# Edge counting placed inside five early matrix products of a four-layer graph network

**Profile.** How to read it: one execution, slowest core, us unless ns; L and a number is a source line. 1 busy time by engine, 2 the same in 40 slices (tenths; PEclk the granted TensorE clock), 3 DMA queues, 4 the chain that set the end, 5 groups by cost and what they waited for, 6 DMA issues and landing times.

```text
span 1331.9 us, 18527 instructions
## 1 busy us (share of the span) xinstructions
PE 1217.2 (91%) x6234; PEld 1062.8 (80%) x6234; DVE 873.6 (66%) x1320; ACT 613.0 (46%) x705; POOL 415.8 (31%) x396
## 2 busy tenths in 40 slices
PE   6789998999999989999988997999899899999896
PEld 3468977667699777676877987997899899999885
DVE  7995625999754269997734535432775688888555
ACT  2244324777633257775332334322333465565431
POOL 3420001889700029895000000000000367777200
PEclk9999998999999989999998978989999899999998
DMA  6327527333055273330421510330455755555240
GB/s 197 116 87 260 165 73 235 96 95 95 0 168 188 78 207 95 95 95 29 153 75 41 166 48 1 110 116 1 133 189 159 246 155 150 160 152 156 65 143 24
DMA packets 51917, 160.36 MB, mean 120 GB/s; under 512 B 6114, under 2 KB 8880, under 8 KB 51728
## 3 DMA queue, kind: packets, MB, share of 16 engines
q1 hardware_dynamic: 41392, 116.57, 29.4%
q0 software_dynamic: 7968, 36.97, 9.3%
q10 hardware_dynamic: 2496, 5.97, 1.2%
HBM read 150.05 MB, written 7.86 MB: 119 GB/s over the span
## 4 chain that ended last, share of the span: by engine, by line
PE 75%; DVE 9%; ACT 4%; DMA 4%; issue 3%; POOL 2%; SPq 1%; ACTq 0%; POOLq 0%; DVEq 0%
PE ps L1396 32%; PE ps L1557 11%; PE ps L1545 6%; PE ps L1701 6%; PE ps L1689 5%; PE ps L1655 4%; PE ps L1456 3%; PE ps L1609 2%; PE ps L1529 2%; DMA G<-hA_rows,src_col 2%; DMA G<-in_L_gnn_query_embs 1%; PE ps L1446 1%; PE ps L1596 1%; DVE G L1094 1%; PE ps L1631 1%
## 5 line engine op out<-in xcount | busy, mean ns | idle before, releaser
L942 DVE TENSOR_TENSOR wlo<-raw,whi 128x1536 fp32r<-128x1536 f32 x108 | 189.4, 1758 | 168.4 <-ACT whi L672 167.7
L672 ACT ACTIVATE whi<-raw 128x1536 fp32r<-128x1536 f32 x108 | 160.4, 1487 | 215.3 <-PE ps L1396 199.6
L1094 DVE TENSOR_TENSOR G<-ps,G 128x768 f32<-128x768 f32 x256 | 241.5, 957 | 22.9 <-ACT ps L788 10.8
L585 POOL TENSOR_TENSOR raw<-G 128x768 f32<-128x768 f32 x128 | 233.2, 1823 | 61.4 <-DVE G L1094 32.5
L788 ACT ACTIVATE ps<-ps 128x768 f32<-128x768 f32 x256 | 203.2, 795 | 61.6 <-PE ps L1545 61.3
L1545 PE MATMUL ps<-R 128*128 128x384 f32 x512 | 205.0, 484 | 12.0 <-DVE G L1094 6.5
L1557 PE MATMUL ps<-raw,cst 128*128 128x384 f32 x512 | 208.0, 490 | 2.7 <-ACT raw L782 1.4
L1396 PE MATMUL ps<-whi,thi 128*128 128x384 f32 x672 | 173.9, 340 | 17.0 <-DVE tlo L956 9.4
L1396 PE MATMUL ps<-whi,tlo 128*128 128x384 f32 x672 | 172.6, 338 | 0.0
L1396 PE MATMUL ps<-wlo,thi 128*128 128x384 f32 x672 | 172.5, 337 | 0.0
L1545 PEld LDWEIGHTS ps<-R 128*128 128x128 f32 x512 | 98.5, 196 | 82.9 <-issue 12.5
(11 more groups left out here) (166 smaller groups left out, 1524.6 us busy)
## 6 DMA issues: line engine op xcount, KB each, us to landing
raw<-in_weights SPq DMA_DIRECT2D x108, 768.0 KB, 4.4
G<-in_L_gnn_query_embs SPq DMA_DIRECT2D x64, 192.0 KB, 4.9
R<-qg_parts SPq DMA_DIRECT2D x32, 192.0 KB, 3.7
R<-hg_parts SPq DMA_DIRECT2D x24, 192.0 KB, 3.0
G<-in_edges POOLq DMA_DIRECT2D x22, 192.0 KB, 3.6
G<-in_edge_attr_T SPq DMA_DIRECT2D x22, 147.0 KB
G<-in_query_T SPq DMA_DIRECT2D x2, 768.0 KB, 5.1
qg_parts<-R ACTq DMA_DIRECT2D x2, 768.0 KB, 7.0
```

The costliest lines, as they stand in the source:

```text
L585: pool.tensor_tensor(psumm[:, s], prod[:, k % 4, 0], prod[:, k % 4, 1], ALU.add).then_inc(sum_done[s], 1)
L672: act.activation(whi[:, p % PIECES], raw[:, p % PIECES], ACT.Copy).then_inc(w_hi, 1)
L942: dve.tensor_tensor(wlo[:, p % PIECES], raw[:, p % PIECES], whi[:, p % PIECES], ALU.subtract).then_inc(w_lo, 1)
L1094: dve.tensor_tensor(two(prod[:, k % 4, a]), slot(k, a), two(qrep[:, s, a]), ALU.mult).then_inc(mul_done[turn_of(k, a)[0]], 1)
```

**Starting point.**

| | us |
|---|---|
| median of three runs | 1329.95 |
| lowest, highest | 1327.63, 1332.42 |
| the profiled execution's own time | 1333.62 |
| its span | 1331.9 |
| TensorE busy | 1217.2 (91%) |
| VectorE busy | 873.6 (66%) |
| ScalarE busy | 613.0 (46%) |
| GpSimd busy | 415.8 (31%) |

**Reference program.**

```python
h = relu(layernorm(x))
# layer 0, first round: products of h with W_rel[0..2] and W_root, means over edges by type
xr  = einsum('ni,rio->rno', h, W_rel)
out = h @ W_root + bias
for r in range(3):
    s = segment_sum(where(etype == r, xr[etype, src], 0), dst)
    c = segment_sum(etype == r, dst)
    out += s / maximum(c, 1)[:, None]
# the gate needs, of the queries alone:
qg = einsum('blf,gf->blg', q, Wg[:, F:]) + bg
# layer 3, one weight for each edge:
ew = sigmoid(relu(edge_attr @ edge_W1 + edge_b1) @ edge_W2 + edge_b2)
```

**Patch.** The order of the work ahead of `root` is new. The x rows are loaded first, normalised and transposed; six edge tiles follow; then `rel0`, `rel1`, `rel2`, `qg0`, `qg1` run in this order, and behind each half piece (12 matmuls) stand two edge tiles: 4 tiles in each of 15 pieces. The weights lie in memory in that order. These five products all use the first half of PSUM, the table of counts three banks of the second half and the logits its fourth bank, two tiles in it at a time. ScalarE and VectorE split each piece of weights two pieces ahead, between tiles. The column sums and transposes of the counts stand between pieces of `root`. Loops over the tiles became written-out code.

```diff
-UNITS = (["qg0", "qg1"]
+UNITS = (["a.rel0", "a.rel1", "a.rel2", "qg0", "qg1"] + ...
-JOBS = (["counts", "qg0", "qg1", "T.a"]
-        + ["a.rel0", "countT", "countrow", "a.rel1", "a.rel2", "a.root", ...
+JOBS = (["T.a", "a.rel0", "a.rel1", "a.rel2", "qg0", "qg1", "counts", "countrow", "countT"]
+        + ["a.root", ...
+EARLY = UNITS[:5]
+BEFORE, PER_PIECE = 6, 4
+def half(j):
+    if j <= ROOT_JOB:
+        return int(JOBS[j] in SECOND)        # counts, countrow, countT
+    return (j - ROOT_JOB) % 2
...
 # ScalarE
+            for n in range(2):
+                attributes(n)
+            norm_std(0)
             columns("a")
+            split_to(0, 0)
+            for n in groups_from(GROUP * 2, BEFORE + PER_PIECE):
+                attributes(n)
+            split_to(0, 2)
...
+            for p in range(PIECES * len(EARLY)):
+                split_to(0, p + PIECES - 1)
+                for n in groups_from(*next_tiles(p)):
+                    attributes(n)            # waits for z_here >= 3 * (n - 1)
+                if p < KB:
+                    act.activation(qhi[:, p], qraw[p // 3][:, p % 3], ACT.Copy).then_inc(q_hi, 1)
+                if p % PIECES == PIECES - 1:
+                    name = EARLY[p // PIECES]
+                    ... split_parts(name, ...) if name[:2] == "qg" else take(name, ...)
...
 # VectorE
+            def edge_tile(e):
+                count_hot(e)
+                if e >= 2 and e % 2:
+                    edge_logit(e - 3)
+                    edge_logit(e - 2)
...
+            for e in range(GROUP):
+                edge_tile(e)
             columns("a")
+            split_to(0, 0)
+            for e in range(GROUP, BEFORE):
+                edge_tile(e)
+            split_to(0, 2)
+            for p in range(PIECES * len(EARLY)):
+                for e in range(PER_PIECE):
+                    if e == PER_PIECE // 2:
+                        split_to(0, p + PIECES - 1)
+                    edge_tile(BEFORE + PER_PIECE * p + e)
+                if p % PIECES == PIECES - 1:
+                    ... split_parts(name, ...) or take(name, ...)
...
 # TensorE
-            for q in range(6):
-                edge_tile(0, q, first=q == 0)
-            with pe.Fori(1, STEPS - 1) as i:
-                for q in range(6):
-                    edge_tile(i, q)
...
-            queries(0)
-            queries(1)
-            turn_rows("a")
+            turn_rows("a")
+            for e in range(BEFORE):
+                edge_tile(e)
+            for n, name in enumerate(EARLY):
+                def between(i, kk, n=n):
+                    for e in range(2):
+                        edge_tile(BEFORE + PER_PIECE * (PIECES * n + i) + 2 * kk + e)
+                open_job(name)
+                ...
+                product(unit(name), name, ..., between)
...
+            def between_root(i, kk):
+                if (i, kk) == (0, 1):
+                    sum_counts()
+                elif (i, kk) == (1, 1):
+                    turn_counts()
```

More of the change, by code:

```diff
@@ L51 @@
 NO_EDGE = -1e30
-UNITS = (["qg0", "qg1"]
-         + [f"{l}.{w}" for l in "ab" for w in ("rel0", "rel1", "rel2", "root", "hg", "al1", "al2")]
+UNITS = (["a.rel0", "a.rel1", "a.rel2", "qg0", "qg1"] + [f"a.{w}" for w in ("root", "hg", "al1", "al2")]
+         + [f"b.{w}" for w in ("rel0", "rel1", "rel2", "root", "hg", "al1", "al2")]
          + ["gat1.0", "gat2.0", "rgat1.0", "rgat1.1", "rgat1.2", "rgat2.0", "rgat2.1", "rgat2.2"]
@@ L81 @@
          "T.agg2": 10, "gat1.pt0": 15, "gat2.pt0": 15, "rgat1.pt0": 24, "rgat2.pt0": 34}
+EARLY = UNITS[:5]
+BEFORE, PER_PIECE = 6, 4
+ROOT_JOB = JOBS.index("a.root")
+SECOND = {"counts", "countrow", "countT"}
+def half(j):
+    if j <= ROOT_JOB:
+        return int(JOBS[j] in SECOND)
+    return (j - ROOT_JOB) % 2
 def unit(name):
@@ L236, in build @@
         half_bias = r(7168, D)
-        qraw = g(0, KB, B * L)
+        qraw = [v.rearrange("p a b -> p (a b)").rearrange("p (k n) -> p k n", k=KB // 2) for v in (cnt[:], nat[:])]
         cT = g(4608, NT, NREL * N)
@@ L270, in flat @@
         def flat(j, n):
-            s = 4 * (j % 2)
+            s = 4 * half(j)
             return ps[:, s:s + 4, :].rearrange("p b c -> p (b c)")[:, 0:n]
         def rows(j, t, w=HALF):
-            s = 4 * (j % 2) + 2 * t
+            s = 4 * half(j) + 2 * t
             return ps[:, s:s + 2, 0:w]
@@ L417, in build, with z_out, count_out, groups_from @@
         heads_before = {n: sum(ATT[m][1] for m in att_names[:i]) for i, n in enumerate(att_names)}
-        Z_BANK = 4 * ((job("counts") + 1) % 2)
+        def z_out(e, w):
+            return ps[:, 4 * half(job("counts")) + 3, (e % 2) * EW:(e % 2) * EW + w]
+        def count_out(a, b):
+            return ps[:, 4 * half(job("counts")):4 * half(job("counts")) + 3, :].rearrange("p b c -> p (b c)")[:, a:b]
+        def groups_from(a, b):
+            return [n for n in range(TILES // GROUP) if a <= GROUP * n < b]
+        def next_tiles(p):
+            return BEFORE + PER_PIECE * (p + 1), BEFORE + PER_PIECE * (p + 2)
         def turn_of(k, a):
@@ L440, in _, with attributes, piece @@
         def _(sp):
[L441 to L445, removed]
+            def attributes(n):
+                if n >= 2:
+                    sp.wait_ge(ea_split, n - 1)
+                sp.dma_start(ea[0:EK, n % 2, :], d["edge_attr_T"][:, n * GROUP * P:(n + 1) * GROUP * P]).then_inc(ea_here[n % 2], 16)
+            def piece(p):
+                w = d["weights"].rearrange("(u k p) f -> u p k f", k=2, p=P)
+                if p >= PIECES:
+                    sp.wait_ge(w_lo, p - PIECES + 1)
+                sp.dma_start(raw[:, p % PIECES], w[p]).then_inc(raw_here[p % PIECES], 16)
             def weights(a, b):
                 w = d["weights"].rearrange("(u i k p) f -> (u i) p k f", i=PIECES, k=2, p=P)
-                def load(u):
+                with sp.Fori(a, b) as u:
                     for i in range(PIECES):
[L453 to L466, removed]
+                        sp.wait_ge(w_lo, u * PIECES + (i + 1 - PIECES))
+                        sp.dma_start(raw[:, i], w[bass.ds(u * PIECES + i, 1)].rearrange("o p k f -> (o p) k f")).then_inc(raw_here[i], 16)
             def gate_loads(l):
@@ L509, in gate_reload @@
                 sp.wait_ge(al_here, 3 * l + 1)
-            attributes(0)
+            sp.dma_start(x[:], d["x"].rearrange("(t p) f -> p t f", p=P)).then_inc(x_here, 16)
+            for n in range(2):
+                attributes(n)
+            for p in range(PIECES):
+                piece(p)
+            for n in groups_from(GROUP * 2, BEFORE + PER_PIECE):
+                attributes(n)
             q = d["query_T"].rearrange("(k p) n -> p k n", p=P)
             for h in range(2):
[L515 to L519, removed]
+                sp.dma_start(qraw[h], q[:, 3 * h:3 * h + 3]).then_inc(q_here, 16)
+            for p in range(PIECES * len(EARLY)):
+                a, b = next_tiles(p)
+                piece(p + PIECES)
+                for n in groups_from(a + 2 - (2 if p == 0 else 0), b + 2):
+                    attributes(n)
+            weights(unit("a.hg"), unit("a.al2") + 1)
             gate_loads(0)
@@ L536, in _, with split_attributes, split_queries @@
             pool.wait_ge(ones_set, 1)
[L538 to L555, removed]
+            low = slice(EA, 2 * EA)
+            def split_attributes(n):
+                pool.wait_ge(ea_hi, n + 1)
+                pool.tensor_tensor(eap[low, n % 2], ea[low, n % 2], eap[low, n % 2], ALU.subtract).then_inc(ea_split, 1)
+            def split_queries(k, done):
                 pool.wait_ge(q_hi, k + 1)
-                pool.wait_ge(ea_split, 2 * k + 2 * (STEPS - KB + 1))
-                block = slice(k, k + 1) if isinstance(k, int) else bass.ds(k, 1)
-                pool.tensor_tensor(qlo[:, block], qraw[:, block], qhi[:, block], ALU.subtract).then_inc(q_lo, 1)
+                pool.wait_ge(ea_split, done)
+                pool.tensor_tensor(qlo[:, k], qraw[k // 3][:, k % 3], qhi[:, k], ALU.subtract).then_inc(q_lo, 1)
                 pool.wait_ge(q_lo, k + 1)
[L564 to L568, removed]
             def store_low_parts(at, dram):
@@ L571, in store_low_parts @@
                 pool.dma_start(by_tile(dram), glo.bitcast(F32)).then_inc(lo_stored, 16)
-            for i in range(2):
-                store_low_parts(i, d["qg_parts"][1][i * N:(i + 1) * N])
+            for n in range(2):
+                split_attributes(n)
+            for n in groups_from(GROUP * 2, BEFORE + PER_PIECE):
+                split_attributes(n)
+            pool.wait_ge(set_up, 4)
+            pool.wait_ge(ea_split, len(groups_from(0, BEFORE + PER_PIECE)))
+            pool.tensor_tensor(bias[64:P], braw[64:P], half_bias[64:P], ALU.subtract).then_inc(bias_here, 1)
+            pool.wait_ge(bias_here, 1)
+            for p in range(PIECES * len(EARLY)):
+                for n in groups_from(*next_tiles(p)):
```

(221 more changed lines are left out.)

42 lines of the change are left out of this document (19 added, 23 removed).

**Effect.** The kernel now needs 0.76% more time.

| | before | after |
|---|---|---|
| median of 14 runs each, us | 1329.1 | 1337.74 |
| lowest, highest | 1322.31, 1332.42 | 1331.87, 1345.4 |
| the profiled execution's own time | 1333.62 | 1338.77 |
| its span | 1331.9 | 1336.8 |
| TensorE, VectorE busy | 1217.2, 873.6 | 1212.4, 862.2 |

The ratio is 1.0076, 95% interval 1.0052 to 1.010: the kernel became slower. The medians differ by 8.6 us, and 0.76% would be 10 us.

A forecast was written before the change was run, and what follows sets the result against it. TensorE was taken to bound the interleaved stretch: 33 start + 61 products + 48 tiles + 1.4 biases + 11 seams + 17 root = 171.4 us against 175.36. With 4 us saved, it predicted 1326 us, range 1315 to 1338.

The forecast's parts named there:

- VectorE bounds the counting: Counting in the kernel before: VectorE busy 71.81 of 73.50 us for 66 tiles, 1.11 us a tile; TensorE only 58.38.
- TensorE would bound the mixed stretch: Interleaved products and tiles: a piece costs TensorE 7.4 us and VectorE 6.2 us, so TensorE is the bound.
- 7.4 us a piece: TensorE's cost in the interleaved stretch: 4.2 us of product plus four tiles of about 0.80 us with logit matmuls.
- a third of a product: TensorE's product work in one interleaved piece, taken as 4.2 us, with a product at 12.90 us.
- rival of the way up: Interleaved stretch: two-tile TensorE-VectorE handshakes add 0.7 us to each of 15 pieces, 10 us; slower by over 0.3%: 0.25.
- The mixed stretch was to run at its pace from 33 us: Start: after x, normalisation, transposes and splits, full pace only from 33 us, with six tiles and half a piece done.
- The seams were to cost 11 us: Between products sharing one half of PSUM, each waits until the one before is read: about 11 us in all.
- The counts were to be applied from 171.4 us: End of the reordered part: the summed terms put the applied counts at 171.4 us against 175.36, 4 us saved.
- everything behind that point stays as it is: Behind the start of the applied counts: no change, so the 4 us saved ahead of it carries to the total.
- oversold at 19 us: Counting in the kernel before: TensorE waited 19 us, which interleaving could win back; start and seams take most of it.

**Why the prediction was wrong.**

It forecast 1326 us, 4 us faster; the kernel takes 1337.7 against 1329.1 us, 0.76% slower. The time lies just inside its upper bound of 1338, which is luck: the way of the change was wrong, and two costs were left out of the sum.

The main cause of the slowdown is that the new order starts the interleaved stretch 17 us later and puts five serial seams into it, at which TensorE waits until one half of PSUM has been read. From there to the point at which the counts are applied it is faster, seams counted in, by only 12.5 us in one profile and 8.9 us in the other. The seams are the part that decides. With the same kernel but ScalarE reading each finished product before its attribute and query copies, the time on another chip was 1328.05 us where the kernel before took 1325.96; with the reads cut to a twelfth it was 1326.56 against 1326.43; with the kernel unchanged 1338.51. An earlier start alone gave 1331.42. The two remedies were not tried together, and no run takes the slowed clock away and leaves the waits. By the profiles, reading first cut the idle time of TensorE from tile 6 to the applied counts from 12.0 to 4.5 us; what it gained beyond these 7.5 us is put down to the clock and not shown by itself.

Point by point:

- That VectorE bounds the counting and TensorE would bound the mixed stretch was right. Half a piece with two tiles took 3.69 us (62.84 to 66.53), as forecast (7.4 us a piece). The forecast took 4.2 us as a third of a product, where its own row of 12.90 us gives 4.3; two halves of 2.12 us bear out the 4.2. VectorE and TensorE did not hold each other up inside the products (TensorE was busy 16.41 of the 16.50 us from 64.5 on); its rival of the way up, handshakes that add 0.7 us a piece, is not what happened, and that its 1336 us was near is luck.
- The mixed stretch was to run at its pace from 33 us: it ran from 35.4 us, and its first two tiles, behind a wait of 4.36 us, took 2.8 in place of 1.6 us. The edge constants came 3.8 us later than before (13.3 us), which the forecast did not count: three pieces of weights were loaded beside them. Holding those back brought the constants to 10.5 us. This term was 3.6 us too small.
- The seams were to cost 11 us: the waits came to 11.6 us, so this term was right. The step that failed is that nothing was added for what follows a wait. In the stretches with a seam, 7.5 to 14 us long, the granted clock fell to between 0.77 and 0.88 of full in one or both profiles, which mixes the levels of 2.4 and 1.2 GHz, and the biases, half pieces and tiles behind the waits ran slowly: 3.8 us in one execution, 7.2 us in another. By the Trainium skill, "TensorE: Matmul & The Clock Gate", Part 1, an idle array goes back to half clock, and the point at which it reaches full clock again differs from run to run. The two profiles agree on the difference between runs, as what follows equal waits of 1.9 us costs 0.2 us more in one and 1.8 us more in the other. The trace of the kernel before had the price. Its third product, `rel0`, stands behind a TensorE wait of 3.25 us and takes 14.34 us, not 12.7 (chain of waits, then busy time by stretch, where the granted clock of 0.88 is the third figure from the end and accounts for the 1.7 us):

```profile
117.91 14.34 PE ps L1396 x72
```

```profile
117.90:132.30 14.40, 14.39 (x74) 14.37 (x75) 6.35 (x6) 3.70 (x4) 0.10 (x1) 0.88 0.54 182
```

- The counts were to be applied from 171.4 us: it was 180.0 and 183.5. The difference in the first is 3.6 (start) + 0.6 (waits) + 3.8 (behind the waits) + 0.6 (rest); in the second the third term is 7.2.
- That everything behind that point stays as it is was wrong by 2 to 3 us. The first gate ended that much later after the applied counts in all five profiles of kernels with tiles inside. Its first step waited 3.5 to 4.7 us for the query product to be loaded, against 1.2 and 1.9 before, and the query rows of the next step landed later (9.27 against 7.64 us). What slows them is open. Both loads were also slow with all tiles ahead of the products (a wait of 3.9 us, rows in 8.85 us), though the gate then ended only about 1 us later. Two profiles each put the applied counts at 175.0 us before and 181.8 after on average, 6.8 us apart; with the gate that is about 9.5 us, and the medians differ by 8.6 us in the first comparison and by 12.1 in the one beside the experiments.
- The interleaving itself was oversold at 19 us. The forecast's own row gives TensorE 15.1 us without work in the counting (73.50 - 58.38). The same order with all tiles ahead of the products took 1343.4 us, 5 us more than with them inside. Written out, the counting alone ran at 1.02 us a tile and not 1.11, and its relation seams were waits of 1.1 us with no clock lost, where two of the three interleaved ones were 1.9 us and lost it in one profile of two.

**What to carry to other kernels.**

When work is placed between the parts of a bound engine's product, look at what stands in the helpers' queues at the end of the product: a copy that waits for the interleaved work also delays the read that frees the buffer, and putting the read first saved about 10 us of 1338 here. Count a wait of TensorE with what the clock does behind it, as a range from rows of both kinds. And compare the moment at which the bound engine begins its steady stretch in both orders before you count what the stretch gains.

**What the runs showed of the hardware.**

In the counting of the kernel before, a comparison on VectorE that takes 0.28 us alone took 0.97 to 1.03 us where it met an operation of GpSimd. Timeline of the kernel before, VectorE:

```profile
58.59 0.98 DVE L1004 TENSOR_SCALAR G<-codes,idf 128x256 bf16<-128x256 bf16 x1
...
60.09 1.03 DVE L1004 TENSOR_SCALAR G<-codes,idf 128x256 bf16<-128x256 bf16 x1
...
63.13 0.28 DVE L1004 TENSOR_SCALAR G<-codes,idf 128x256 bf16<-128x256 bf16 x1
```

and GpSimd in the same stretch:

```profile
58.49 0.99 POOL L543 TENSOR_TENSOR R<-G,R 32x384 fp32r<-32x384 f32 x1 [2.92 <-ACT R L714]
59.77 1.27 POOL L561 TENSOR_TENSOR R<-G,R  x1 [0.29 <-POOL R L543]
61.53 0.99 POOL L543 TENSOR_TENSOR R<-G,R 32x384 fp32r<-32x384 f32 x1 [0.50 <-ACT R L714]
```

The slow comparisons end 0.1 us after GpSimd's operation ends. The Trainium skill, "VectorE: DVE Perf Modes", section "Two Vector instructions with no wait between them", says that VectorE in a two-port mode reads through an interface that it shares with GpSimd; these rows agree with such a sharing, and no run here tests it. In the counting of before this made some of the tiles longer (three of every six in this stretch), which is where part of its 1.11 us a tile came from.

The same wait of 1.9 us at the first seam was followed by full clock in one execution (granted clock 1.00 from 57.0 to 64.5 us) and not in the next (0.77 in the same stretch, where 12 matmuls took 3.92 us in place of 2.35). What makes the difference was not tried.
